# Two transformer layers in one block: the first layer's expert results added inside the second attention, the gate loaded first, a new order of routing work

## What was changed

Both layers stand in one block. The semaphores of the two stages are shared by the layers and cleared by GpSimd inside other stages; every engine waits for that and for the last tile of the first experts before its part of the second attention. The second layer's parameters are loaded during the first experts. The combine stage remains only after the last layer: the first layer's results are loaded for four batches at a time (two buffers) and added to x by VectorE inside the second attention, batches 0 to 7 before its steps, 8 to 19 in steps 0 to 2, the rest two batches a step in steps 5 to 10. The gate's sums are formed before the steps, the fold of the output bias moves to step 1 and the fold of the gate into the output projection to steps 3 and 4. GpSimd takes the zeroing of QD over from VectorE (one half of it in layer 0). Routing goes by pairs from batch 16 instead of 20, scatters come in another order of steps, and each group's power is issued ahead of a step's scatters (behind them in step 33 only).

```diff
-PICKS = tuple(range(PICK * k, PICK * k + PICK) for k in range(5)) + (range(20, 22), range(22, 24), range(24, 28), range(28, 30), range(30, 32))
+PICKS = tuple(range(PICK * k, PICK * k + PICK) for k in range(4)) + (range(16, 18), range(18, 20), range(20, 22), range(22, 24), range(24, 28), range(28, 30), range(30, 32))
...
-                return (e + 7, e + 8, e + 9, e + 10) if e < 24 else (e + 7, e + 7, e + 7, e + 8)
+                return (e + 7, e + 8, e + 9, e + 10) if e < 23 else (30, 31, 31, 32) if e == 23 else (e + 7, e + 7, e + 7, e + 8)
...
             def scattered_at(n):
-                found = []
-                for batches in PICKS:
-                    e = batches[-1]
-                    for i, b in enumerate(batches):
-                        if n == (e + 11 + i if e < 19 else e + 11 + i // 2 if e < 22 else 34 if e < 24 else 35 + i // 2 if e < 28 else 37 + i if e < 30 else B + 8):
-                            found.append(b)
-                return found
+                late = {28: (14, 16), 29: (15, 17), 30: (18,), 31: (19,), 32: (20, 21), 33: (22,), 34: (23,), 36: (24,), 37: (25,),
+                        38: (26, 27, 28, 29)}
+                if n in late:
+                    return late[n]
+                return (n - 14,) if n in range(14, 28) else ()
+
+            def raised_at(n):
+                late = {33: 27, 36: 29, 38: 31}
+                e = late[n] if n in late else n - 7
+                return [g for g, batches in enumerate(PICKS) if batches[-1] == e and (n in late or e < 24)]
...
+                def load_results(c):
+                    need(sp, combined, c - 1 if c < 7 else 7)
+                    rows = results[0][0:TRASH].rearrange("(b p c) d -> p b c d", c=2, p=P)
+                    sp.dma_start(R[:, c % 2, :, :, :], rows[:, CHUNK * c:CHUNK * c + CHUNK, :, :]).then_inc(rows_landed[c % 2], 16)
+
+                def early():
+                    sp.wait_ge(cleared, 1)
+                    load_key_weights()
+                    load_biases(bk, "bkP", k_params)
+                    load_other_weights()
+                    load_biases(bq, "bqP", q_params)
+                    load_gate()
+                    load_output_weights()
...
+                    for i in range(4):
+                        sp.wait_ge(y_outs[0][i], 16 * SUBTILES // 4)
+                    load_results(0)
+                    load_results(1)
...
                         load_diagonal(n // 2)
                     if layer == 0 and n == 1:
+                        load_slot_weights()
                         load_tokens(3)
+                    if layer == 1 and n in (0, 1, 2, 3, 5, 7):
+                        load_results({0: 2, 1: 3, 2: 4, 3: 5, 5: 6, 7: 7}[n])
...
                     constants(pool, ident_ready, ones_ready, mask_ready)
+                else:
+                    before(pool)
...
+                if layer == 1:
+                    deviation(0)
+                    nc.gpsimd.memset(QD[:, 0, :, :, :].bitcast(F32), 0.0).then_inc(qd_zeroed[0], 1)
                 deviation(1)
+                nc.gpsimd.memset(QD[:, 1, :, :, :].bitcast(F32), 0.0).then_inc(qd_zeroed[1], 1)
...
-                    for g in groups_at(n, 0):
-                        deviation_after(g)
...
+                    if n != 33:
+                        for g in raised_at(n):
+                            deviation_after(g)
                     for b in scattered_at(n):
                         scatter(b)
-
-                for b in scattered_at(B + 8):
+                    if n == 33:
+                        for g in raised_at(n):
+                            deviation_after(g)
+
+                for b in (30, 31):
                     scatter(b)
...
-                pe.wait_ge(o_params, 48)
-                nc.tensor.transpose(bank_o[:, 0:P], bv[:], ident[:]).then_inc(bvt_done, 1)
+                pe.wait_ge(gate_in, 32 if layer == 0 else 16)
+                nc.tensor.matmul(bank_o[:, P:P + EXPERTS], ones[:], gate[:], start=True, stop=True).then_inc(sums_done, 1)
...
-                    if n == 0:
+                    if n == 1:
                         pe.wait_ge(bvt_ready, 1)
-                        pe.wait_ge(v_ready, 1)
-                        nc.tensor.matmul(bank_o[:, 0:P], bvT[:], wo[:], start=True, stop=True)
-                        pe.wait_ge(gate_in, 32)
-                        nc.tensor.matmul(bank_o[:, P:P + EXPERTS], ones[:], gate[:], start=True, stop=True).then_inc(b_done, 1)
...
-                    if n == 1:
+                        nc.tensor.matmul(bank_o[:, 0:P], bvT[:], wo[:], start=True, stop=True).then_inc(b_done, 1)
+                    if n == 3:
                         pe.wait_ge(wo_in, 16 * 2 * QUADS)
...
+                def combine(c, half_chunk=None):
+                    part = range(CHUNK) if half_chunk is None else range(2 * half_chunk, 2 * half_chunk + 2)
+                    if part.start == 0:
+                        dve.wait_ge(rows_landed[c % 2], 16 * (c // 2 + 1))
+                    for choice in range(2):
+                        if choice == 1:
+                            dve.wait_ge(first_added, c + 1 if half_chunk is None else 2 * c - 4 + half_chunk)
+                        for i in part:
+                            b = CHUNK * c + i
+                            ins = V.scalar_tensor_tensor(X[:, b, 0:D], R[:, c % 2, i, choice, :], weight[:, choice, b:b + 1],
+                                                         X[:, b, 0:D], ALU.mult, ALU.add)
+                        if choice == 0:
+                            ins.then_inc(first_added, 1)
+                    ins.then_inc(combined, 1)
+
                 if layer == 0:
+                    V.memset(QD[:, 0, :, :, :].bitcast(F32), 0.0).then_inc(qd_zeroed[0], 1)
...
+                else:
+                    before(dve)
+                    combine(0)
+                    dve.wait_ge(combined, 1)
...
+                else:
+                    combine(1)
+                    dve.wait_ge(combined, 2)
...
+                        self.apart = stage_steps(PICKS[g])[1] < stage_steps(PICKS[g])[2]
...
                     if n == 0:
                         lean_to(1)
+                        dve.wait_ge(sums_done, 1)
+                        V.scalar_tensor_tensor(gate[:], bank_o[:, P:P + EXPERTS], -1.0 / D, gate[:], ALU.mult, ALU.add).then_inc(gate_ready, 1)
+                    if n == 1:
                         dve.wait_ge(o_params, 48)
                         dve.wait_ge(b_done, 1)
...
+                        if layer == 1:
+                            combine(5 + (n - 5) // 2, (n - 5) % 2)
+                            dve.wait_ge(combined, n + 1)
                         statistics(rows_of(3, 2)[n - 5])
...
-                    if n in (B + 2, B + 4):
-                        low_weights((n - B - 2) // 2)
+                    if n == B + 5:
+                        low_weights(0)
...
+                low_weights(1)
...
+                    if layer == 0 and n == 16:
+                        early(sp)
...
+                    if layer == 0 and n == 2:
+                        clear(pool, attention_numbers, 1)
...
+                def steps(n, r):
+                    step(n, r)
+                    if n == 8:
+                        weigh_choices(dve)
...
-        def combine(inner, y_out, shifts, exp_out, layer):
...
+        def clear(pool, numbers, count):
+            for first in numbers:
+                if first - 1 not in numbers:
+                    last = first
+                    while last + 1 in numbers:
+                        last += 1
+                    pool.sem_clear(range(first, last + 1))
+            nc.gpsimd.memset(flag[:], 0.0).then_inc(cleared, 1)
...
+            def before(engine, last_rows=stages[-1][5] if layer else None):
+                engine.wait_ge(cleared, 1)
+                engine.wait_ge(last_rows, SUBTILES)
...
-                with nc.Block() as block:
...
-                clear_semaphores()
...
+        with nc.Block() as block:
+            @block.sync
+            def _(sp):
+                for stage in stages:
+                    stage[0](sp)
+                last[0](sp)
```

More of the change, by code:

```diff
@@ L156, in routing_constants, with sem, attention @@
             return tokens
-        def attention(inner, layer, gate, gate_b, w_low, w_high, bias, dw, KD, split, shifts, exp_out, tables_ready, pads_in, scattered, gate_in, gu_in, params_read, low_ready):
+        shared = {}
+        def sem(name):
+            if name not in shared:
+                shared[name] = ctx.enter_context(nc.semaphore(name))
+            return shared[name]
+        def attention(layer, place, gate, gate_b, w_low, w_high, bias, dw, KD, split, shifts, exp_out, tables_ready, pads_in, scattered, gate_in, gu_in,
+                      params_read, low_ready, before):
             tag = f"L{layer}"
             scale = (1.0 / D ** 0.5) if layer == 0 else HD ** -0.5
+            free = [place]
```

(177 more changed lines are left out.)

244 lines of the change are left out of this document (89 added, 155 removed).

## What the kernel has to compute

```python
x = x + L0_xattn(layernorm(x), ctx, ctx)
x = x + L0_ffn(layernorm(x))
x = x + L1_xattn(layernorm(x), ctx, ctx)
x = x + L1_ffn(layernorm(x))

def xattn(query, key, value):      # per head; scale 1/sqrt(128) in layer 0, 1/sqrt(8) in layer 1
    q, k, v = query @ Wq.T + bq, key @ Wk.T + bk, value @ Wv.T + bv
    return (softmax(q @ k.T * scale) @ v) @ Wo.T + bo

def ffn(x):                        # F = 408 in layer 0, 256 in layer 1
    scores = softmax(x @ gate.T + gate_b)          # no gate_b in layer 1
    top_w, top_idx = top_k(scores, 2)              # weights divided by their sum
    # layer 0: sum over the two experts of w * (silu((x@gp.T+gpb)*(x@up.T+upb)) @ down.T + downb)
    # layer 1: sum over the two experts of w * ((silu(x@w1.T) * (x@w3.T)) @ w2.T)
```

## The kernel as it stood

| what | value |
|---|---|
| time, median of 3 runs | 902.37 us (895.16 to 909.23) |
| the profiled execution | 904.54 us, span 902.7 us |
| busy: TensorE / VectorE / ScalarE / GpSimd | 78% / 67% / 55% / 47% of the span |
| mean granted TensorE clock | 0.868 of full speed |
| TensorE busy, 40 to 205 us (first attention) | 151.5 of 165 us |
| TensorE busy, 230 to 272 us (routing of the first layer) | 6.2 of 42 us |
| TensorE busy, 272 to 440 us (first experts) | 167.8 of 168 us |
| TensorE busy, 462 to 490 us (between the layers) | 0.3 of 28 us |
| TensorE busy, 530 to 660 us (second attention) | 121.7 of 130 us |

### One profiled run, no edit

How to read it: one execution, slowest core, us unless ns; L and a number is a source line. 1 busy time by engine, 2 the same in 40 slices (tenths; PEclk the granted TensorE clock), 3 DMA queues, 4 the chain that set the end, 5 groups by cost and what they waited for, 6 DMA issues and landing times. The chain is left out here.

```text
span 902.7 us, 21298 instructions
## 1 busy us (share of the span) xinstructions
PE 705.5 (78%) x5746; PEld 533.0 (59%) x5746; DVE 608.0 (67%) x1851; ACT 495.0 (55%) x1322; POOL 424.4 (47%) x509
## 2 busy tenths in 40 slices
PE   3798999998209999999922589999998309999970
PEld 1455555565109999999921346555555208888860
DVE  7456788888657777777747654888889653444435
ACT  2256677777405666666633154677777405666544
POOL 5332467677642333333313131567667743555550
PEclk9569999999659999999975575999999658999995
DMA  7349577655521111211153434556654322222219
GB/s 212 112 124 235 169 199 209 181 165 173 188 65 49 52 53 54 55 55 52 43 167 96 125 100 128 145 166 189 182 170 129 83 65 60 78 78 79 76 51 279
DMA packets 95119, 110.42 MB, mean 122 GB/s; under 512 B 13432, under 2 KB 70072, under 8 KB 94648
## 3 DMA queue, kind: packets, MB, share of 16 engines
q1 hardware_dynamic: 84190, 85.11, 34.4%
q0 software_dynamic: 9984, 23.41, 8.2%
q10 hardware_dynamic: 832, 0.54, 0.3%
HBM read 61.64 MB, written 47.88 MB: 121 GB/s over the span
## 5 line engine op out<-in xcount | busy, mean ns | idle before, releaser
L1240 POOL DMA_INDIRECT results<-Y_F,index x144 | 138.3, 961 | 199.5 <-ACT Y_F L1315 140.4
L879 DVE TENSOR_REDUCE MX_L<-bank 128x4 f32<-128x512 f32 x256 | 164.5, 684 | 73.1 <-PE bank L540 71.6
L741 ACT ACTIVATE E_L<-bank 128x512 f32<-128x512 f32 x256 | 138.5, 594 | 57.3 <-PE bank L554 56.5
L441 POOL DMA_INDIRECT sorted_rows<-XN,IDX_L x128 | 129.5, 1012 | 42.0 <-issue 31.4
L1283 PE MATMUL bank<-dw_L,HT_F 102*128 (+2 forms) x864 | 120.8, 276 | 2.6 <-ACT HT_F L1320 2.6
L1283 PEld LDWEIGHTS bank<-dw_L,HT_F 102*128 102x128 f32 (+2 forms) x864 | 108.3, 192 | 6.6 <-issue 3.5
L1268 PE MATMUL bank<-w_high_L,XH_F 128*128 x288 | 106.3, 369 | 2.8 <-issue 1.1
L449 POOL TENSOR_TENSOR BIG<-BIG,head_mask 128x512 fp32r<-128x512 f32 (+2 forms) x44 | 62.6, 1425 | 88.3 <-issue 57.4
L554 PE MATMUL bank<-QD,KC 97*128 97x512 f32 x256 | 98.9, 469 | 5.3 <-DMA QD<-q_rows_L 2.7
L1339 DVE TENSOR_TENSOR XL_F<-bank,XH_F 128x128 fp32r<-128x128 f32 x144 | 41.2, 286 | 76.8 <-ACT XH_F L1304 76.8
L1268 PE MATMUL bank<-w_low_L,XH_F 128*128 x288 | 92.4, 321 | 0.0
(11 more groups left out here) (180 smaller groups left out, 1416.3 us busy)
## 6 DMA issues: line engine op xcount, KB each, us to landing
k_rows_L<-BIG SPq DMA_DIRECT2D x48, 256.0 KB, 3.4
KC<-k_rows_L SPq DMA_DIRECT2D x16, 768.0 KB, 6.1
q_rows_L<-BIG SPq DMA_DIRECT2D x48, 256.0 KB, 5.2
QD<-q_rows_L SPq DMA_DIRECT2D x128, 96.0 KB
XG_F<-sorted_rows SPq DMA_DIRECT2D x144, 65.0 KB, 1.8
R_C<-results SPq DMA_DIRECT2D x8, 1024.0 KB, 8.4
bias<-in_L_biasB SPq DMA_DIRECT2D x1, 3264.0 KB
results<-Y_F,index POOLq DMA_INDIRECT x144, 2.2
```

Of the source, the lines that this page charges most:

```text
L441: pool.indirect_dma_start(sorted_rows[layer], bass.IndirectOffsetOnAxis(IDX[:, choice, b:b + 1], 0), XN2[:, b, :], None).then_inc(scattere ...
L741: nc.scalar.activation(E[:, g, :, :], by_head(bank_st[g % 2][:]), ACT.Exp, scale=scale).then_inc(exp_done, 1)
L879: V.tensor_reduce(MX[:, n % 2, QUADS * g:QUADS * g + QUADS], by_head(bank_s[g % 2][:]), AX_X, ALU.max, negate=True).then_inc(max_done, 1)
L1240: pool.indirect_dma_start(results[layer], bass.IndirectOffsetOnAxis(index[:, n:n + 1], 0), Y[:, n % 4, :], None).then_inc(y_out[n % 4], 16)
```

## On the chip

Faster: a run takes 1.4% less time than it did.

The changed kernel takes 891.1 us (median of 20 runs) against 905.0 us (20 runs) of the kernel before: 0.9857 of it, 95% interval 0.9829 to 0.9884. It is 1.4% faster, where 863 us was predicted. The profiled execution has a span of 889.2 us against 902.7; its mean granted clock is 0.860 against 0.868.

What follows compares the result with a forecast made beforehand. Outside its gaps the kernel was taken as bound by TensorE, 92% busy or more in attentions and expert stages. The terms summed as 9 + 26 - 5 + 9 = 39 us, from 902.4 to 863 us, range 848 to 880.

Steps and rivals of the forecast that it cites:

- the routing: After each attention: VectorE's 9.1 us wait per layer for powers behind scatters shortens; 4 to 5 us won per layer, 9 in all.
- between the layers: From the load of the first layer's results to the second pair of scores: 19 instead of 45 us, 26 us less.
- a term that the sum put at nothing: Both expert stages: TensorE 92% busy or more, work left alone by the change, so no gain or loss counted there.
- the limit: In the routing, scatters 1.26 us apart fill GpSimd nearly to the end, so only 4 to 5 us per layer counted.
- The first four batches: Between the layers, only four batches of results must come in before the statistics, estimated at 4 us.
- their eight additions: Between the layers, adding the first four batches before the statistics: 8 operations at 0.27 us, 2.2 us.
- the rest: Between the layers, the statistics, projections and first scores keep about 13 us.
- time taken from VectorE: Start of the first attention: 3.47 us of zeroing taken from VectorE, part of the gain of about 9 us there.
- The additions: First eleven steps of the second attention: 56 more additions, 15 us of VectorE, partly hidden behind TensorE; charged 5 us.
- the first layer's start: Start of the first attention: gate loaded early, ending an 8.26 us wait, and zeroing taken from VectorE; about 9 us won.

## Afterwards

### Why the prediction was wrong

The direction was right, the size a third: 39 us were forecast, and 13.9 us measured (905.0 to 891.1). Between the two profiles 13.5 us are won; of the 25.5 that are missing, 11.7 lie in the first experts, 11.1 in the routing of both layers and 6.3 between the layers and in the second attention. The other way, the first attention was 3.6 us shorter from step 1 to step 25, which is not shown to be the change's: the six profiles with the new routing have 141.4 to 149.3 us there, the kernel before 149.4.

The main cause is a term that the sum put at nothing. The forecast said that the change leaves the expert stages alone, and looked at the loads of the second layer's parameters only as something saved between the layers. But these 23 small loads were put in one row into the queue of SyncE, which feeds the experts with their tiles. Issuing them took 15.4 us; four tiles are buffered, at about 2.56 us each, a lead of some 10 us. So TensorE waited 7.53 us for one tile, its granted clock fell to the lower of its two levels, 1.2 of 2.4 GHz, during that wait (0.58 of full speed on average from 300 to 312 us), and the first expert stage grew from 191.7 to 203.4 us. With the same loads issued one behind each tile's load, the stage took 192.8 us. That the row of loads, and not their bytes, made the stage longer is thus shown. What it is worth at the end is less sure: in one timing the kernel with spread loads took 0.9741 of the kernel before (0.9678 to 0.9804), against 0.9836 (0.9771 to 0.9901) of the changed kernel on the same chip, 8.6 us less; in an earlier one it took 0.9853 (0.9749 to 0.9956). So by these two timings the gain with the loads spread is 13 to 23 us, and not 39. The Trainium skill says in DMA: Bandwidth & Descriptors, section Issuing engines are not separate DMA queues, that the sequencer's time to initiate a DMA is usually small relative to the DMA itself. The trace agrees for a single load (0.43 to 0.46 us of issue for each of three 64 KB parameters, which land 2.1 to 2.3 us after it in the median); but 23 loads at 0.4 to 0.8 us of issue made a row long enough to starve TensorE.

The second miss, nearly as large, is the routing: 4 to 5 us per layer were forecast from the 9.1 us that VectorE waited for powers (variances raised to -1/2 by GpSimd) queued behind scatters. That wait vanished as forecast, and TensorE's wait for the picks in the first layer fell from 20.3 to 8.6 us. But from step 25 to the first expert tile the first layer took 87.1 us (87.2 before) and the second 86.1 (83.9 before): TensorE's wait for the first sorted tile grew from 12.0 to 18.3 us in the first layer. The prediction had named the limit, GpSimd's scatters 1.26 us apart nearly to the end, and still counted a gain behind it. In the new order twelve scatters stand behind the last group's power instead of six; in the second layer the last twelve start 64.4 us after step 25 instead of 59.3 and end at 81.4 instead of 78.0. That this order is the reason was not tested alone. With the routing alone put back, the second layer's stretch was 1.5 us shorter and the kernel took 0.9915 of the kernel before (0.9875 to 0.9954); whether the new routing wins a few us elsewhere stays open.

The third miss is a matter of size. Between the layers the time from the load of results to the second pair of scores fell by 22 us (45.5 to 23.4), where 26 were forecast. The first four batches came in after 4.1 us, as estimated, but their eight additions took 4.08 us and not 2.2 beside GpSimd's split of the heads, and the rest took 15.3 us and not 13. In that rest, 3.2 us are GpSimd's zeroing of QD, which the forecast counted as time taken from VectorE and not as work that holds VectorE up: the normalization of four batches took 4.34 us instead of 1.11 beside it, and with the zeroing moved behind the next powers it took 1.11 us and the first maximum came 3.2 us sooner.

The additions were forecast at 5 us for 56 of them in the first eleven steps; eight of the 56, those of batches 4 to 7, ran ahead of the steps in 2.30 us. Their price is not settled. Step 0 lost 5.8 us of what was won (9.4 us from the second pair of scores to step 1, against 3.6 before), in which VectorE waits 2.75 us for the next results and its eight additions take 3.69 us beside a split of the heads; steps 1 to 25 took 1.5 us more than before, at the same mean clock of 0.86. With the later additions narrowed to 2 columns, step 0 and steps 1 to 25 gave back 7.4 us in a single profile, but most of that goes with the granted clock, 0.90 instead of 0.86 over steps 1 to 25.

Right was the first layer's start: with the gate loaded early the second pair of scores came at 18.84 instead of 28.15 us, and 9.2 us were won by step 1, as forecast.

### What to carry to other kernels

A load that is moved off the critical path still takes issue time on the queue that it is moved to. Look at what else that queue feeds: count the issues, compare their sum with the lead that the buffers give, and spread them one per round where it is longer. Where an operation waits for two chains, price a change of one by the end of the other, and when work moves to GpSimd, look at which VectorE operations will run beside it. Before the difference of two profiles is put down to an edit, compare the granted clock of the very stretch.

### What the runs showed of the hardware

- GpSimd work held VectorE operations up for about as long as the two ran side by side. Four normalizations took 4.34 us and ended 0.65 us after the end of a 3.51 us zeroing by GpSimd, against 1.11 us without it; eight additions took 4.08 or 5.29 us beside GpSimd's multiplication of the heads, against 2.30 us alone. The Trainium skill, SBUF — State Buffer, section Who interferes with whom, has both cases: VectorE in a two-port mode contends with GpSimd, and a VectorE instruction with two SBUF inputs contends with GpSimd instructions that read SBUF. The trace agrees in both cases; it does not show the mode that the normalization ran in.
- A wait of 7.53 us in TensorE cost 10.6 us: tiles 16 to 19 of the first experts took 20.9 us, against 10.2 us for the four tiles behind them and 10.25 us for the same four in the kernel before. The clock fell to its lower level during the wait and stayed there until 312 us (a matmul takes 0.54 us at that level and 0.35 us at the upper).
- The same work takes longer where the granted clock is lower: in two profiles of the kernel with spread loads, steps 1 to 25 of the second attention took 152.2 us at a mean of 0.83 and 157.4 us at 0.80.
